# A cross-attention and expert layer: K weight in four pieces, V bias on the attention output, last value tile in halves, a new table of begins

## Chip, cores and metric

One Trainium2 chip, all 8 cores running the same program, each on its own sequence of the batch. The metric is the device time of the slowest core in microseconds. A core has five engines with a queue each: TensorE (PE, with PEld for its weight loads), VectorE (DVE), ScalarE (ACT), GpSimd (POOL) and SyncE (SP), which issues nearly all DMAs here. Engines meet only through semaphores, and each works through its own queue in order.

## The reference

All of it is float32, 1024 tokens of width 512 per core:

```python
q, k, v = ln(x) @ Wq + bq, ctx @ Wk + bk, ctx @ Wv + bv      # 16 heads of 32
scores = q @ k.T / sqrt(32), masked to |i - j| <= 128
out = softmax(scores) @ v                                     # per head
x = x + out @ Wo + bo
s = sigmoid(ln(x) @ expert_sel.T)                             # 16 experts
gates = top 4 of s, divided by their sum, times route_scale
x = x + sum_e gates[:, e] * (relu(ln(x) @ keys[e]) @ values[e])   # keys 512x128, values 128x512
```

Each row of softmax adds up to 1, so a bias on v and the same bias on the attention output are the same thing.

## The kernel before

**Precision.** Each float32 operand of a matmul is kept as a pair, a rounded high part and the low rest, and each product is three matmuls (PRODUCTS). So each operand is made in two steps: ScalarE casts the high part ("weight", "round", "o_hi", "turn2_hi", "split", "act_hi"), and VectorE or GpSimd subtracts it for the low part ("weight_lo", "evac", "o_lo", "turn2_evac", "split_lo", "act_lo").

**Work.** Two blocks of 512 tokens. "Jobs" build the operands: tc_t and tx_t turn a 128-token tile of context or normalised x (four transposes, L989); k_g_h and q_g_h make K and Q of four heads (group g) for token half h (12 matmuls, L998, in three parts); v_t makes V of tile t (12 matmuls, L1007). Jobs take PSUM banks in a ring: five for the start-up jobs, two for the six after them, one for all that follow (job_ring), and a job waits until the one before it in its bank has been emptied (wait_left). K and Q of the second block go to HBM and come back stacked ("store" L582 to L588, "load_stack"); Q has one stage slot.

Attention runs over 128 units (a head and a 128-query tile): scores in PSUM (L1039 and L1020), mask with the row maximum on VectorE (L849), exponential on ScalarE (L727), inverse on VectorE (L858), norm on GpSimd (L664), turn on TensorE (L1055), move of the turned probabilities out of PSUM by ScalarE or VectorE as the string MOVED_BY_ACT says (L509, L511), and the product with V (pv, L1075) that gathers in one bank. Then the output projection (L1094), residual, layernorm, router (L1112), and 32 expert runs (16 per block): hidden (12 matmuls, L1132), act_hi and act_lo, and four value tiles of three matmuls (L1157), each added into x2 by VectorE (L940) and, after the last expert, stored (L518). Expert runs of block 0 are interleaved with attention of block 1; the last 16 runs stand alone.

**Weights.** Each of Wk, Wq, Wv, Wo comes in two halves of 512 KB into two raw slots (L529): K and Q by columns (rows of 1 KB), V and O by rows. ScalarE casts each half (L698); VectorE takes the low part of halves 0, 2, 4, 6, 7 (L794), GpSimd of the others (L650). A load waits for the low half that was made from its slot. The biases of Q and K are columns of 128 values, applied while the job is emptied (L709, L823). The V bias is a broadcast 128x512 tile, which VectorE adds while it empties a V job (L832). At L742 ScalarE copies the attention output as its high part, and L865 subtracts it.

**Order.** The table TIMES holds for each kind of step a begin in hundredths of a microsecond. All steps are sorted by it, and each engine issues its own steps in that order. The numbers serve for nothing else: nothing waits for a time.

## Time and profile before

| | |
|---|---|
| time, median of 3 runs | 416.89 us (416.85 to 416.89) |
| the profiled execution | 416.25 us, its slowest core's span 414.4 us |
| spans of the 8 cores | 412.3 to 414.4 us |
| TensorE busy | 388.5 us, 94% of the span |
| VectorE busy | 288.1 us, 70% |
| ScalarE busy | 199.3 us, 48% |
| GpSimd busy | 179.8 us, 43% |
| chain that ended last | TensorE 86%, VectorE 5%, DMA 3% |

The span is from the first to the last instruction of the slowest core. Busy is the time in which an engine has an instruction of its own in work. The chain is followed back from the last instruction, each step to what released it.

### The profile page before, as it was taken

What the parts mean: (1) busy time and instruction counts of PE and PEld (TensorE: products, weight loads), DVE (VectorE), ACT (ScalarE), POOL (GpSimd) and SP (SyncE); (2) the same over time, 40 slices, a digit from 0 to 9 for tenths busy, and PEclk for the clock granted to TensorE, in tenths of its full rate; (3) what the DMA queues carried; (4) which work ended last, traced back from release to release, by engine and by line L of the source; (5) the groups of instructions that cost most, each with busy time, mean ns of one, the idle gap of its engine ahead of it and who ended that gap; (6) DMA issues with size and microseconds to landing.
All of it is one profiled execution on the core that took longest, in us unless ns stands there. A gap on an engine that the chain in (4) does not pass through costs nothing.

```text
span 414.4 us, 6998 instructions; the slowest of 8 cores (412.3 to 414.4 us)
## 1 busy us (share of the span) xinstructions
PE 388.5 (94%) x2212; PEld 297.3 (72%) x2212; DVE 288.1 (70%) x725; ACT 199.3 (48%) x485; POOL 179.8 (43%) x229
## 2 busy tenths in 40 slices
PE   2879969999799998999999999999989999999996
PEld 2668748676566676766776877788768888888884
DVE  3564677678776886796978785488596555566665
ACT  3245664468685875675676762222223233322320
POOL 1402254244444429733555659323244444444430
PEclk9999988999999998999999999999999999999999
DMA  7943360000346968205411133302232633333302
GB/s 208 264 127 115 129 219 9 2 2 0 104 119 156 214 212 203 97 2 135 115 52 51 53 84 121 102 2 76 76 103 77 201 105 101 98 85 97 103 1 101
DMA packets 38452, 42.69 MB, mean 103 GB/s; under 512 B 3328, under 2 KB 23808, under 8 KB 38416
## 3 DMA queue, kind: packets, MB, share of 16 engines
q1 hardware_dynamic: 37552, 40.68, 34.6%
q10 hardware_dynamic: 864, 1.57, 1.0%
q8 instruction: 18, 0.29, 0.3%
q14 instruction: 18, 0.15, 0.1%
HBM read 34.90 MB, written 6.82 MB: 101 GB/s over the span
## 4 chain that ended last, share of the span: by engine, by line
PE 86%; DVE 5%; DMA 3%; issue 2%; ACT 1%; DVEq 0%; SPq 0%; POOL 0%; ACTq 0%
PE bank L1132 21%; PE bank L1157 20%; PE bank L998 11%; PE bank L1055 9%; PE bank L1007 6%; PE bank L1094 6%; PE bank L1075 5%; PE bank L1039 3%; PE bank L1020 3%; DMA c_in<-ctx_dram 2%; PE bank L989 1%; DMA q_scratch<-q_stage 1%; PE bank L1112 1%; DVE wv_lo L794 1%; PE bank L1104 1%
## 5 line engine op out<-in xcount | busy, mean ns | idle before, releaser
L940 DVE SCALAR_TENSOR_TENSOR x<-bank,gates,x 128x512 f32<-128x512 f32 x128 | 90.8, 744 | 46.8 <-PE bank L1157 46.2
L664 POOL TENSOR_SCALAR probs<-probs,row_inv 128x384 f32<-128x384 f32 (+1 forms) x128 | 70.4, 564 | 92.2 <-DVE row_inv L858 92.0
L727 ACT ACTIVATE probs<-neg_scores,neg_max 128x384 f32<-128x384 f32 (+1 forms) x128 | 75.2, 589 | 41.2 <-DVE neg_max L849 37.0
L849 DVE CUSTOM_DVE_ANT_0 neg_scores<-bank,window 128x384 f32<-128x384 f32 (+1 forms) x128 | 63.7, 517 | 12.7 <-PE bank L1020 6.7
L682 POOL TENSOR_TENSOR values_lo<-raw_expert,values_hi 128x512 fp32r<-128x512 f32 x32 | 41.3, 1292 | 49.4 <-ACT values_hi L766 49.4
L1055 PE MATMUL bank<-ident,probs 128*128 128x128 f32 x352 | 56.6, 283 | 1.3 <-DVE probs_t L511 1.0
L682 POOL TENSOR_TENSOR keys_lo<-raw_expert,keys_hi 128x512 fp32r<-128x512 f32 x32 | 41.4, 1294 | 33.6 <-ACT keys_hi L766 33.6
L1055 PEld LDWEIGHTS bank<-ident,probs 128*128 128x128 f32 x352 | 42.1, 143 | 15.9 <-issue 8.0
L774 ACT ACTIVATE active_hi<-bank 128x512 fp32r<-128x512 f32 x32 | 19.1, 596 | 70.8 <-PE bank L1132 39.9
L1157 PE MATMUL bank<-values_hi,active_hi 128*128 128x512 f32 x128 | 51.7, 404 | 0.2 <-DVE x L940 0.2
L1132 PE MATMUL bank<-x_t_hi,keys_hi 128*128 128x512 f32 x128 | 50.6, 395 | 1.2 <-DVE active_lo L928 1.2
L1157 PE MATMUL bank<-values_hi,active_lo 128*128 128x512 f32 x128 | 50.0, 391 | 0.0
L1132 PE MATMUL bank<-x_t_hi,keys_lo 128*128 128x512 f32 x128 | 49.9, 390 | 0.0
L1157 PE MATMUL bank<-values_lo,active_hi 128*128 128x512 f32 x128 | 49.9, 390 | 0.0
L1132 PE MATMUL bank<-x_t_lo,keys_hi 128*128 128x512 f32 x128 | 49.9, 390 | 0.0
L509 ACT COPY probs_t<-bank 128x384 f32<-128x384 f32 (+1 forms) x74 | 32.1, 450 | 24.4 <-PE bank L1055 23.8
L511 DVE COPY probs_t<-bank 128x384 f32<-128x384 f32 (+1 forms) x54 | 27.9, 521 | 9.0 <-PE bank L1055 8.6
L766 ACT CAST values_hi<-raw_expert 128x512 fp32r<-128x512 f32 x32 | 19.8, 618 | 27.6 <-PE bank L1157 27.6
L1132 PEld LDWEIGHTS bank<-x_t_hi,keys_hi 128*128 128x128 f32 x128 | 24.1, 188 | 6.3 <-DVE active_lo L928 1.6
L1157 PEld LDWEIGHTS bank<-values_hi,active_hi 128*128 128x128 f32 x128 | 24.0, 188 | 6.2 <-DVE x L940 1.4
L1157 PEld LDWEIGHTS bank<-values_hi,active_lo 128*128 128x128 f32 x128 | 24.0, 188 | 5.1
L1132 PEld LDWEIGHTS bank<-x_t_hi,keys_lo 128*128 128x128 f32 x128 | 24.0, 188 | 5.1
(122 smaller groups left out, 661.7 us busy)
## 6 DMA issues: line engine op xcount, KB each, us to landing
raw_expert<-L_ffn_keys_dram SPq DMA_DIRECT2D x32, 256.0 KB, 2.9
raw_expert<-L_ffn_values_dram SPq DMA_DIRECT2D x32, 256.0 KB, 2.6
stack_k<-k_scratch SPq DMA_DIRECT2D x12, 320.0 KB, 7.7
stack_q<-q_scratch SPq DMA_DIRECT2D x12, 256.0 KB, 4.4
c_in<-ctx_dram SPq DMA_DIRECT2D x4, 512.0 KB, 9.0
x_in<-x_dram SPq DMA_DIRECT2D x4, 512.0 KB, 7.3
k_scratch<-k_stage SPq DMA_DIRECT2D x4, 512.0 KB, 3.2
q_scratch<-q_stage SPq DMA_DIRECT2D x4, 512.0 KB, 6.9
```

The lines of the kernel that those rows point to most:

```text
L509: eng.copy(dst, src).then_inc(pt_by_act, 1)
L511: eng.tensor_copy(dst, src).then_inc(pt_by_dve, 1)
L664: pool.tensor_scalar(p, p, row_inv[:, u % RING:u % RING + 1], 1.0, ALU.mult, ALU.mult).then_inc(normed, 1)
L682: pool.tensor_tensor(split_w[what][1][:, n % 2, :], raw_expert[number % NRAW][:], split_w[what][0][:, n % 2, :].bitcast(F32), ALU.subtract ...
L727: act.activation(probs[:, u % RING, lo:hi], neg_scores[:, u % NSM, lo:hi], ACT.Exp, bias=neg_max[:, u % RING:u % RING + 1], scale=-1.0, ac ...
L849: dve.tensor_tensor_reduce(out=neg_scores[:, u % NSM, lo:hi], in0=bank[score_ring(u)][:, lo:hi], in1=window[:, lo:hi], scale=-SCALE, scala ...
L940: dve.scalar_tensor_tensor(out=x2[blk][:, t, :], in0=bank[value_ring(n * TB + t)][:], scalar=gates[:, blk, t, e:e + 1], in1=x2[blk][:, t, ...
L998: last = pe.matmul(dst[:], w[q][a][:, c, g * P:g * P + P], x_t[s][:, c] if q == "q" else c_t[s][:, half * TB:half * TB + TB, c], start=(m ...
L1007: last = pe.matmul(dst[:], c_t[s][:, t, c], w["v"][a][:, c, :], start=(m == 0), stop=(m == 3 * C - 1))
L1055: last = pe.transpose(bank[turn_ring(u)][:, col:col + P], probs[:, u % RING, col:col + P], ident[:])
L1132: last = pe.matmul(hidden_bank[:], split_w["keys"][a][:, n % 2, c * P:c * P + P], x2_t[blk][s][:, c, :], start=(c == 0 and m == 0), stop=( ...
L1157: last = pe.matmul(bank[value_ring(number)][:], active[a][:, n % 2, t * P:t * P + P], split_w["values"][v][:, n % 2, :], start=(m == 0), s ...
```

## The change

The K weight is loaded, cast and split in four pieces of 128 columns, one per job group, in place of two halves of 256; each K job waits for its own piece. Two pieces share a raw slot, and the Q half that follows into the slot waits for both. Each piece has its own semaphore. The load order of SyncE becomes context 0, K piece 0, context 1, K pieces 1 to 3, K bias, x 0, x 1, Q bias, V bias. The V bias is a column tile like those of Q and K; the broadcast load is gone. ScalarE empties V jobs with a plain copy (v_copy, semaphore v_free), and the bias is added in o_hi (an activation with a bias) and in o_lo. The last value tile (run 31, tile 3) is made, added and stored in two halves of 256 columns, in two PSUM banks. MOVED_BY_ACT has 87 ones, where it had 74 (units 0 to 31: 20 and 17; 32 to 63: 17 and 15; 64 to 95: 25 and 21; 96 to 127: 25 and 21). TIMES is new throughout; JOBS, the rings and RING are as before.

The begins give these orders on VectorE at the start, from the split of context tile 3 on:

```text
before: evac_tc_3  ln_stats_0..3  evac_k_0_0  evac_k_1_0  ln_apply_0..3  evac_tx_0  evac_tx_1  sel_split  evac_k_2_0
after:  evac_tc_3  weight_lo_k_1  weight_lo_k_3  ln_stats_0  evac_k_0_0  ln_stats_1  ln_apply_0  evac_k_1_0
        ln_apply_1  ln_stats_2  ln_stats_3  ln_apply_2  evac_tx_0  ln_apply_3  evac_tx_1  evac_k_2_0
```

and around the V weight, first ScalarE, then VectorE, then TensorE:

```text
before: exp_6 move_3 exp_7 weight_v_0 round_k_3_1 weight_v_1 exp_8
after:  exp_6 exp_7 exp_8 exp_9 weight_v_0 round_k_3_1 weight_v_1 move_4
before: mask_8 move_4 evac_k_3_1 move_5 weight_lo_v_0 mask_9
after:  mask_10 invert_4 mask_11 move_3 weight_lo_v_0 evac_k_3_1 move_5 mask_12
before: job_k_3_1 score_rows_8 turn_4 turn_5 turn_6 turn_7 begin_v_0
after:  job_k_3_1 turn_4 score_rows_12 turn_5 turn_6 turn_7 turn_8 begin_v_0
```

At the end VectorE's order is add_30_0, act_lo_31, add_30_1 before and add_30_0, add_30_1, act_lo_31 after.

The diff (of TIMES, the kinds that are spoken of, as far as they fit a line):

```diff
@@ -36,9 +36,9 @@
-HALVES = (("k", 0), ("k", 1), ("q", 0), ("q", 1), ("v", 0), ("v", 1), ("o", 0), ("o", 1))
+PIECES = (("k", 0), ("k", 1), ("k", 2), ("k", 3), ("q", 0), ("q", 1), ("v", 0), ("v", 1), ("o", 0), ("o", 1))
-SPLIT_BY_DVE = (0, 2, 4, 6, 7)
+SPLIT_BY_DVE = (0, 1, 3, 4, 6, 8, 9)
@@ -57,159 +57,159 @@
-MOVED_BY_ACT = tuple(c == "1" for c in "10010011011111101000001111000110000101100110101000110110011001101110100001111111111101000101101111110110110011011110011010100111")
+MOVED_BY_ACT = tuple(c == "1" for c in "11001011100011111111010010111001110110100110010011100101010101011100110101010101111111111111111110110111111111001111110111011110")
...
-        "job": (509, 555, 898, 948, 1196, 1289, 1380, 1471, 1562, 1653, 2006, 2059, 2105, 2222, 2325, 2415, 2461,
+        "job": (409, 455, 798, 848, 1096, 1189, 1280, 1371, 1464, 1555, 1853, 1981, 2034, 2127, 2218, 2309, 2409,
...
-        "weight": (711, 1093, 2674, 2990, 4923, 5094, 13707, 13812),
+        "weight": (611, 993, 1054, 1140, 2687, 2911, 5026, 5198, 13644, 13807),
-        "weight_lo": (824, 1207, 2788, 3103, 5238, 5208, 13826, 13948),
+        "weight_lo": (701, 1084, 1125, 1211, 2801, 3025, 5168, 5311, 13811, 13933),
-        "load_context": (320,),
+        "load_context": (560,),
-        "load_rest": (400,),
+        "load_rest": (440,),
-        "ln_stats": (1286, 1413, 1539, 1666, 5900, 6046, 6245, 6440),
+        "ln_stats": (1461, 1661, 1969, 2095, 6042, 6223, 6528, 6708),
-        "ln_apply": (1940, 1994, 2047, 2100, 6637, 6829, 6934, 7112),
+        "ln_apply": (1788, 1915, 2222, 2344, 6351, 6474, 6837, 6973),
+        "v_copy": (6040, 6447, 6843, 7340, 7849, 12229, 12847, 13750),
...
@@ -233,8 +233,8 @@
-        "round": of("round", [job for job in JOBS if job[0] != "v"]), "evac": of("evac", JOBS), "store": of("store", stored),
-        "load_weight": of("load_weight", HALVES[2:]), "weight": of("weight", HALVES), "weight_lo": of("weight_lo", HALVES),
+        "round": of("round", [job for job in JOBS if job[0] != "v"]), "evac": of("evac", [job for job in JOBS if job[0] != "v"]), "v_copy": of("v_copy", range(NT)), "store": of("store", stored),
+        "load_weight": of("load_weight", PIECES[4:]), "weight": of("weight", PIECES), "weight_lo": of("weight_lo", PIECES),
...
@@ -302,7 +302,7 @@
-        bias = {n: always(f"bias_{n}", [P, C]) for n in "qk"}
+        bias = {n: always(f"bias_{n}", [P, C]) for n in "qkv"}
...
@@ -322,7 +322,6 @@
-        bias_v = at(138, "bias_v", [P, D])
...
@@ -358,8 +357,8 @@
-        got_raw = [sem(f"got_raw{i}") for i in range(2)]
-        got_sel, got_const, got_bias = sem("got_sel"), sem("got_const"), {n: sem(f"got_bias_{n}") for n in "qk"}
+        got_raw = [sem(f"got_raw{i}") for i in range(len(PIECES))]
+        got_sel, got_const, got_bias = sem("got_sel"), sem("got_const"), {n: sem(f"got_bias_{n}") for n in "qkv"}
...
@@ -371,7 +370,7 @@
-        job_full, job_hi, job_free = sem("job_full"), sem("job_hi"), sem("job_free")
+        job_full, job_hi, job_free, v_free = sem("job_full"), sem("job_hi"), sem("job_free"), sem("v_free")
...
@@ -389,14 +388,18 @@
-                return whole[:, :, half * (D // 2):(half + 1) * (D // 2)]
+                cols = P if name == "k" else D // 2
+                return whole[:, :, half * cols:(half + 1) * cols]
...
-            return raw_rows[:, weight_number(name, half) % 2].rearrange("p (c n) -> p c n", c=C if name in "kq" else RAW_HALF)
+            slot = raw_rows[:, half // 2 if name == "k" else half]
+            if name == "k":
+                return slot[:, half % 2 * C * P:(half % 2 + 1) * C * P].rearrange("p (c n) -> p c n", c=C)
+            return slot.rearrange("p (c n) -> p c n", c=C if name == "q" else RAW_HALF)
...
-            return HALVES.index((name, half))
+            return PIECES.index((name, half))
...
@@ -417,7 +420,10 @@
-            eng.wait_ge(job_free, nth("evac", *jobs[number]))
+            if jobs[number][0] == "v":
+                eng.wait_ge(v_free, nth("v_copy", jobs[number][1]))
+            else:
+                eng.wait_ge(job_free, nth("evac", *jobs[number]))
...
@@ -510,13 +516,19 @@
+        def columns(n, t):
+            step = D // 2 if (n, t) == (RUNS - 1, TB - 1) else D
+            return [(part, slice(part * step, (part + 1) * step)) for part in range(D // step)]
...
-            eng.wait_ge(added, nth("add", blk * NE + NE - 1, t))
-            eng.dma_start(out[0, (blk * TB + t) * P:(blk * TB + t + 1) * P, :], x2[blk][:, t, :]
-                          ).then_inc(out_stored, 16)
+            for part, cols in columns(blk * NE + NE - 1, t):
+                eng.wait_ge(added, nth("add", blk * NE + NE - 1, t) + part)
+                eng.dma_start(out[0, (blk * TB + t) * P:(blk * TB + t + 1) * P, cols], x2[blk][:, t, cols]
+                              ).then_inc(out_stored, 16)
...
@@ -528,7 +540,7 @@
-                                 ).then_inc(got_raw[number % 2], 16)
+                                 ).then_inc(got_raw[number], 16)
...
@@ -549,11 +561,13 @@
-                load_raw_weight("k", 1)
+                for g in range(1, GROUPS):
+                    load_raw_weight("k", g)
+                load_bias("k", bk)
...
-                load_bias("k", bk)
...
+                load_bias("v", bv)
...
@@ -565,12 +579,14 @@
-                        sp.dma_start(bias_v[:], bv.partition_broadcast(P)).then_inc(got_const, 16)
...
-                        wait_weight_lo(sp, weight_number(*args) - 2)
+                        name, half = args
+                        earlier = (("k", 2 * half), ("k", 2 * half + 1)) if name == "q" else ((("q" if name == "v" else "v"), half),)
+                        for piece in earlier:
+                            wait_weight_lo(sp, weight_number(*piece))
...
@@ -625,7 +641,7 @@
-                sp.wait_ge(out_stored, 16 * NT)
+                sp.wait_ge(out_stored, 16 * (NT + 1))
...
@@ -666,7 +682,7 @@
-                            pool.wait_ge(got_const, 48)
+                            pool.wait_ge(got_const, 32)
...
@@ -694,7 +710,7 @@
-                        act.wait_ge(got_raw[number % 2], 16 * (number // 2 + 1))
+                        act.wait_ge(got_raw[number], 16)
...
@@ -716,6 +732,10 @@
+                    elif kind == "v_copy":
+                        t = args[0]
+                        act.wait_ge(job_full, nth("job", "v", t))
+                        act.copy(v_all[:, t, :], job_bank(("v", t))[:]).then_inc(v_free, 1)
...
@@ -739,7 +759,10 @@
-                        act.copy(o_t[0][st % GROUPS][:], o_bank[:]).then_inc(o_hi, 1)
+                        if st == 0:
+                            act.wait_ge(got_bias["v"], 16)
+                        act.activation(o_t[0][st % GROUPS][:], o_bank[:], ACT.Identity,
+                                       bias=bias["v"][:, st % GROUPS:st % GROUPS + 1]).then_inc(o_hi, 1)
...
@@ -824,12 +847,6 @@
-                    elif kind == "evac" and args[0] == "v":
-                        t = args[1]
-                        if t == 0:
-                            dve.wait_ge(got_const, 48)
-                        dve.wait_ge(job_full, nth("job", *args))
-                        dve.tensor_tensor(v_all[:, t, :], job_bank(args)[:], bias_v[:], ALU.add).then_inc(job_free, 1)
...
@@ -862,8 +879,10 @@
-                        dve.tensor_tensor(o_t[1][st % GROUPS][:], o_bank[:], o_t[0][st % GROUPS][:].bitcast(F32),
-                                          ALU.subtract).then_inc(o_free, 1)
+                        dve.scalar_tensor_tensor(out=o_t[1][st % GROUPS][:], in0=o_bank[:],
+                                                 scalar=bias["v"][:, st % GROUPS:st % GROUPS + 1],
+                                                 in1=o_t[0][st % GROUPS][:].bitcast(F32), op0=ALU.add, op1=ALU.subtract
+                                                 ).then_inc(o_free, 1)
...
@@ -936,10 +955,11 @@
-                        dve.wait_ge(value_done, nth("value", n, t))
-                        dve.scalar_tensor_tensor(out=x2[blk][:, t, :], in0=bank[value_ring(n * TB + t)][:],
-                                                 scalar=gates[:, blk, t, e:e + 1], in1=x2[blk][:, t, :],
-                                                 op0=ALU.mult, op1=ALU.add).then_inc(added, 1)
+                        for part, cols in columns(n, t):
+                            dve.wait_ge(value_done, nth("value", n, t) + part)
+                            dve.scalar_tensor_tensor(out=x2[blk][:, t, cols], in0=bank[value_ring(n * TB + t + part)][:, cols],
+                                                     scalar=gates[:, blk, t, e:e + 1], in1=x2[blk][:, t, cols],
+                                                     op0=ALU.mult, op1=ALU.add).then_inc(added, 1)
...
@@ -992,8 +1012,8 @@
-                            if g % 2 == 0 and half == 0 and not part:
-                                wait_weight_lo(pe, weight_number(q, g // 2))
+                            if half == 0 and not part and (q == "k" or g % 2 == 0):
+                                wait_weight_lo(pe, weight_number(q, g if q == "k" else g // 2))
...
@@ -1068,7 +1088,7 @@
-                            pe.wait_ge(job_free, nth("evac", "v", k))
+                            pe.wait_ge(v_free, nth("v_copy", k))
...
@@ -1084,6 +1104,7 @@
+                            pe.wait_ge(v_free, NT)
...
@@ -1153,10 +1174,14 @@
-                        for m, (a, v) in enumerate(PRODUCTS):
-                            last = pe.matmul(bank[value_ring(number)][:], active[a][:, n % 2, t * P:t * P + P],
-                                             split_w["values"][v][:, n % 2, :], start=(m == 0), stop=(m == 2))
-                        last.then_inc(value_done, 1)
+                        for part, cols in columns(n, t):
+                            if part:
+                                pe.wait_ge(added, earlier + part + 1)
+                            dst = bank[value_ring(number + part)][:, cols]
+                            for m, (a, v) in enumerate(PRODUCTS):
+                                last = pe.matmul(dst, active[a][:, n % 2, t * P:t * P + P], split_w["values"][v][:, n % 2, cols],
+                                                 start=(m == 0), stop=(m == 2))
+                            last.then_inc(value_done, 1)
```

## Rows read from the trace of the kernel before

**Rows 1.** Windows: busy us (and instructions) per engine, granted TensorE clock, DMA share, GB/s.

```profile
100.00:110.00 10.00, 7.20 (x69) 4.59 (x70) 8.90 (x27) 7.59 (x22) 3.22 (x6) 1.00 0.09 23
150.00:170.00 20.00, 18.34 (x89) 14.04 (x88) 14.49 (x52) 11.61 (x35) 16.37 (x22) 0.91 0.74 213
170.00:310.00 140.00, 137.07 (x777) 103.91 (x776) 105.85 (x280) 69.56 (x177) 67.82 (x83) 1.00 0.26 71
310.00:400.00 90.00, 90.00 (x399) 74.52 (x398) 55.38 (x84) 28.43 (x50) 42.52 (x33) 1.00 0.34 101
```

**Rows 2.** Chain that ended last: start us, length us, what.

```profile
1.73 7.67 DMA c_in<-ctx_dram
...
12.82 8.25 PE bank L998 x24
...
21.10 0.70 ACT kq L709
...
21.82 0.75 DVE kq L823
...
22.57 0.47 DVE x_in L818
...
23.17 1.08 PE bank L989 x8
...
84.70 0.73 PE bank L1039 x12
85.43 0.81 PE bank L1055 x6
```

**Rows 3.** Windows around the V weight.

```profile
53.00:58.00 5.00, 1.58 (x11) 0.88 (x9) 5.00 (x7) 3.02 (x7) 2.86 (x2) 1.00 0.57 212
59.00:66.00 7.00, 6.99 (x31) 5.27 (x30) 4.94 (x20) 4.26 (x13) 3.43 (x7) 0.51 0.47 150
```

**Rows 4.** Timeline: start us, length us, engine, line, operation, idle before it.

```profile
31.81 0.48 PE L998 MATMUL bank<-x_t_hi,wq_hi 128*128 128x512 f32 x1
...
54.65 2.35 POOL L650 TENSOR_TENSOR wv_lo<-raw_weight,wv_hi 128x1024 fp32r<-128x1024 f32 x1 [1.14 <-ACT wv_hi L698]
...
54.89 3.18 DVE L794 TENSOR_TENSOR wv_lo<-raw_weight,wv_hi 128x1024 fp32r<-128x1024 f32 x1
...
58.17 0.47 PE L1007 MATMUL bank<-wv_hi,c_t_hi 128*128 128x512 f32 x1 [2.60 <-DVE wv_lo L794]
```

**Rows 5.** Windows at the start, for the DMA rate.

```profile
3.00:4.00 1.00, 0.00 (x0) 0.00 (x0) 0.00 (x0) 0.00 (x0) 0.00 (x0) 1.00 0.94 341
5.00:6.00 1.00, 1.00 (x6) 0.86 (x5) 0.00 (x0) 0.55 (x1) 0.00 (x0) 1.00 1.08 202
22.00:24.00 2.00, 0.83 (x8) 0.83 (x9) 2.00 (x5) 0.17 (x1) 0.00 (x0) 1.00 0.97 299
```

**Rows 6.** Groups by line: busy us, mean ns, idle before.

```profile
L727 ACT ACTIVATE probs<-neg_scores,neg_max 128x384 f32<-128x384 f32 (+1 forms) x128 | 75.2, 589 | 41.2 <-DVE neg_max L849 37.0 <-PE bank L1055 3.6
...
L509 ACT COPY probs_t<-bank 128x384 f32<-128x384 f32 (+1 forms) x74 | 32.1, 450 | 24.4 <-PE bank L1055 23.8
...
L511 DVE COPY probs_t<-bank 128x384 f32<-128x384 f32 (+1 forms) x54 | 27.9, 521 | 9.0 <-PE bank L1055 8.6
...
L832 DVE TENSOR_TENSOR v_all<-bank,bias_v 128x512 f32<-128x512 f32 x8 | 5.5, 691 | 4.3 <-PE bank L1007 3.9
...
L794 DVE TENSOR_TENSOR wk_lo<-raw_weight,wk_hi 128x1024 fp32r<-128x1024 f32 x1 | 1.2, 1226 | 1.0 <-ACT wk_hi L698 1.0
```

**Rows 7.** Timeline of TensorE at two of its stops.

```profile
104.31 0.66 PE L989 MATMUL bank<-ident,x_in 128*128 128x128 f32 x4 [1.17 <-DVE x_t_lo L838]
...
157.54 0.47 PE L1094 MATMUL bank<-wo_hi,o_t 128*128 128x512 f32 x1 [1.37 <-DVE q_stage L823]
```

**Rows 8.** Timeline of the last tiles.

```profile
407.17 4.69 DVE L940 SCALAR_TENSOR_TENSOR x<-bank,gates,x 128x512 f32<-128x512 f32 x7
...
410.17 0.39 PE L1157 MATMUL bank<-values_hi,active_lo 128*128 128x512 f32 x1
```

87 lines of the change are left out of this document (43 added, 44 removed), and 198 rows, old and new, of the table TIMES.

## Prediction

> **What bounds the kernel now.** I read the long stretches of the windows view first. From 310 to 400 us TensorE is busy for all 90.00 us, and VectorE for 55.38; there only fewer matmuls would help, and the change removes none (it makes 3 of them into 6 half-size ones). So whatever the change brings or costs has to come from stretches in which TensorE stands still or runs slowly. The same view shows them: 2.80 us idle in 100 to 110, 1.66 in 150 to 170, 2.92 in 170 to 310 [rows 1]. Then I read the start in the chain of waits: it runs through the second context load (c_in, issued at 1.73, in at 9.40), 24 K matmuls from 12.82 to 21.07, and the first x tile is turned only at 23.17, 2.1 us after them, because the layernorm apply (22.57) stood in VectorE's queue behind the K split of 21.82 [rows 2]. Third, the windows around 55 us: in 53 to 58 TensorE is busy 1.58 us of 5 while VectorE is busy 5.00, and in 59 to 66 the granted clock is 0.51, the 1.2 GHz level, after that pause [rows 3]. The cause is in the timeline: the two low halves of the V weight [rows 4].
>
> **The start.** A K half is 512 KB in rows of 1 KB; a piece is 256 KB in rows of 512 B, and one piece instead of one half now stands ahead of the second context load. If time went by bytes, 262 KB at 202 GB/s (5 to 6 us, where the K half moves) would be 1.3 us saved; if it went by rows, nothing, since there are 512 rows in both [rows 5]. Between them: 2 KB rows at 341 GB/s are 96 ns each on one of 16 engines, 1 KB rows at 299 GB/s 55 ns; a line through both gives 34 ns for 512 B, so a piece takes 32 x 34 ns = 1.1 us where a half takes 1.75, 0.66 saved. With 202 GB/s for the 1 KB rows the line gives 74 ns and 0.2 saved. I take 0.5: c_in lands at 8.9, the first K matmul starts at 12.3. All four pieces take 1 to 5 us more of the queue than two halves by the same two lines, less 0.8 for the V bias broadcast that is dropped (256 KB at 341 GB/s) and that stands behind x_in. When x_in lands no row says; in the new order only the first statistics come before k_0_0 ends, all others after 19 us, so a delay of some us is hidden.
> *The skill's rule:* the Trainium skill (DMA: Bandwidth & Descriptors, Specifications) sets line rate from 512 B on. By it a piece would move like the 2 KB rows, 262 KB at 341 GB/s = 0.77 us saved and no queue time added; the 202 GB/s of the 1 KB rows speaks against it, though two kinds of load are mixed in that row.
> From here VectorE's order decides. Matmuls of k_0_0 and k_1_0 keep their durations (8.25 us together [rows 2]; the first half of them is the slower one, some 5.3, since the clock comes up only behind it). k_0_0 ends at 17.6; ScalarE 0.69 and VectorE 0.75 empty it by 19.15 (the rows of 21.10 and 21.82); the statistics of x tile 1 take about 1.0, apply 0 0.5 (row of 22.57), to 20.7, just when k_1_0 ends (20.55). So the wait of 2.1 us at the first x turn goes, but a new one comes: apply 1 stands behind the split of k_1_0 (21.3 to 22.05), so the second turn starts at 22.55 and k_2_0 at 23.1. Statistics 2 and 3, applies 2 and 3 and the splits of x tiles follow on VectorE without a gap, the low half of the first Q half ends at 30.7, and q_0_0 starts at 30.75 where it now starts at 31.81 [rows 4]. Together **-1.1 us**; bounds +0.3 (no DMA gain, x_in 5 us late) and -2.6 (0.5 and all of 2.1).
>
> **The V weight.** Now ScalarE is through with the second high half just ahead of 54.65, where GpSimd's low half starts, for 2.35 us, and VectorE's runs from 54.89 for 3.18, though the same operation on the K weight takes 1.23 alone; 54.89 + 3.18 is 57.00 (GpSimd's end) + 1.07. TensorE waits for it until 58.17 [rows 4, 6]. So the two serialise, GpSimd first. In the new order VectorE's low half stands ahead of the split of k_3_1 and ScalarE makes the second high half only after that job, 1.7 us after the first; VectorE is then through before GpSimd begins. ScalarE has two exponentials more ahead (2 x 0.59 [rows 6]); I let 0.5 of them fall into its waits, +0.7; with the start's -1.1 GpSimd begins at 54.3 and ends at 56.6, and the V job starts at 56.7: -1.5 in all. Ahead of it the new table has one more row of scores (0.73 for 12 matmuls) and one more turn (0.81 for two) [rows 2], 1.1 us of work taken out of later. Beyond the start's 1.1 that is 0.4 + 1.1 = **-1.5**. Bounds: -3.4 (all of the 3.42 us idle in 53 to 58) and +1.0 (nothing gained, and the exponentials' delay). I take the clock's fall as staying: a pause of some 2 us is left.
> *The skill's rule:* the Trainium skill (SBUF — State Buffer, SBUF: two separate sides) says that a VectorE operation with two SBUF inputs and a GpSimd one exclude each other for their whole length. By that rule, the trace agrees: 3.18 us beside 1.23. If instead both still start together, the same rule gives back 1.07 of the 1.5. At the start it gives one new collision, the 128x512 low piece 2 on GpSimd against piece 3 on VectorE, which job k_3_0 needs only at about 27 us.
>
> **VectorE's load.** The V evacuation leaves it (eight, 5.5 us), and of the 128 probability moves 13 go to ScalarE (54 to 41, x 0.521 = 6.8 us); its o splits become as long as a K split, 0.75. ScalarE takes 13 x 0.450 = 5.9 and eight copies at no more than the 0.70 of its biased 128x512 cast (21.10 [rows 2]) = 5.6, and the o casts become such biased casts: 11.5 us [rows 6]. Where VectorE is late this counts. In 100 to 110 it is busy 8.90 us and TensorE waits for its x splits, 1.17 us at 104.31 alone [rows 1, 7]. In the new order the o split of that stretch (0.7 us) stands ahead of the x turns rather than among them, and of units 32 to 63 two moves fewer are VectorE's, 1.0 us; of these 1.7 I take two thirds as reaching TensorE, **-1.2** (bounds 0 and -2.8). At 157.54 the output projection waits 1.37 us for the last Q split, whose ScalarE cast stands behind the store that frees the single stage slot [rows 7]. The new order puts more scores and turns between those jobs and the projection, so I take half, **-0.7** (0 and -1.4). Of the 2.92 us idle in 170 to 310 I take **-0.4** (0 and -2.9). ScalarE's 11.5 us more: it is busy 7.59 of 10 us even in 100 to 110 [rows 1], but the emptying of V banks now stands behind exponentials; I charge **+0.4** (0 and +7, the slower rival below).
>
> **The end.** The last matmul starts at 410.17, yet VectorE adds seven tiles in one unbroken run from 407.17 for 4.69 us, to 411.86 [rows 8]. The last add is late by the queue of adds, not by its matmuls, so cutting the tile in halves lets no add start earlier; it costs one more instruction's overhead, under 0.1, while half of the tile's store starts 0.35 earlier and the second store's issue follows it. **0**, bounds -0.4 and +0.3. The new place of the low activation split behind two adds in place of one delays the last value tiles by about 0.3, which the same run of adds covers.
>
> **The sum.** -1.1 - 1.5 - 1.2 - 0.7 - 0.4 + 0.4 + 0 = **-4.5 us**. The profiled execution takes 416.25 (span 414.4 and 1.85 around it), so 411.75; it stands 0.64 below the median of 416.89, which gives **412.4**.
>
> **Rivals.**
> *The clock comes back too (409.0).* 59 to 66 us at 0.51 does in 7 us what takes half at full clock, 3.4 us lost [rows 3]. If the shorter pause keeps the 2.4 GHz level, 4.5 + 3.4 = 7.9 are saved. For it: in 100 to 110 TensorE was busy 7.20 of 10 and the clock stayed at 1.00. Against: 150 to 170 has a mean of 0.91 with only 1.66 us idle [rows 1].
> *The waits move (415.2).* The order of work is a forecast of durations; in another order TensorE stops at other operands. Then the start's 1.1 and about 0.6 of the rest remain, -1.7. For it: the probability chain (mask, exponential, inverse, norm, turn, move) has the same length, and VectorE was 5.00 of 5.00 busy in 53 to 58. Against: VectorE has 5.5 + 6.8 = 12.3 us less to do.
> *The change does nothing in sum (416.7).* The 512 B rows cost as much as 1 KB rows, c_in lands as now, x_in 5 us later; the 2 us lost at the x turns cancel the V weight's gain.
> *Slower: ScalarE holds V's bank (419.4).* After the first fill jobs all jobs share one PSUM bank, so what follows a V job starts only when ScalarE's copy is through, behind whatever exponentials (0.59 each) stand in its queue. If each of the three late V jobs waits for two of them, that is 3 x 1.2 = 3.6 us, and a pause in that stretch sets off a clock fall like the one now (3.4): 7.0 - 4.5 = +2.5. It decides from where the copy comes later than the work placed behind a V job, about a row of scores and two turns, 0.73 + 0.81 = 1.5 us. For it: ScalarE gets all of the load that VectorE loses. Against: in 100 to 110 it is 7.59 busy where VectorE is 8.90.
>
> **How the numbers follow.** Forecast 0.50, with its own range -2.5 to -6.5 (410.4 to 414.4); clock back as well 0.17; waits move 0.16; nothing 0.08; slower 0.09. Faster by over 0.2% (0.83 us, about what can be told from no change): 0.50 + 0.17 + 0.16 = 0.83; within 0.08; slower 0.09. The range leaves out the slower rival's larger part and the far end of the clock's: 408.4 to 416.3.
>
> **What would show it.** Right: first K matmul at 12.3 (11.8 to 12.6); the first x turn without a wait and the second with one of about 1 us; q_0_0 near 30.7; the V low half on VectorE at 1.2 us, not 3.2; first V matmul near 56.8; granted clock still about 0.5 for some us behind it; less than 1.5 us idle around the four x turns of the second block; seven or eight adds back to back at the end. Wrong: c_in landing at 9.4 again, TensorE idle behind a ScalarE V copy, a new clock fall elsewhere, or a stretch between 170 and 310 that loses what came in.

## The result: slower, 426.78 us where 412.4 was predicted

| | before | changed |
|---|---|---|
| time, median of 4 runs | 416.87 us (416.68 to 416.89) | 426.78 us (426.37 to 445.78) |
| ratio | | 1.0226 [1.0202, 1.0251] |
| profiled execution, its slowest core's span | 416.25 us, 414.4 us | 426.37 us, 424.5 us |
| TensorE busy | 388.5 us, 94% | 403.3 us, 95% |
| VectorE busy | 288.1 us, 70% | 275.7 us, 65% |
| ScalarE busy | 199.3 us, 48% | 209.0 us, 49% |

The prediction is wrong: in these runs the change makes the kernel 10 us slower, above the whole range (408.4 to 416.3). VectorE moved as foreseen (-12.4 us for -12.3), ScalarE nearly (+9.7 for +11.5). TensorE did not: it is busy 14.8 us longer, with only three matmuls more, of half size. The ratio sets executions in which some cores ran at a lower clock against executions of the kernel before in which none did; where no core does, the changed kernel is faster, at 0.986 of the time (changed_third and changed_fourth below).

**Where the time went.** The first view is the one of the cores: span and mean granted TensorE clock of each in the changed kernel.

```profile
core 0: 406.1 us, clock 0.996
core 1: 406.6 us, clock 1.000
core 2: 405.7 us, clock 0.999
core 3: 405.9 us, clock 1.000
core 4: 423.6 us, clock 0.929
core 5: 423.0 us, clock 0.928
core 6: 424.0 us, clock 0.925
core 7: 424.5 us, clock 0.925
```

Before, the eight spans were 412.3 to 414.4 us at clocks of 0.987 to 0.992. So four cores gained 7 us, and four lost 10, and the metric is the slowest core. It is not an accident of one execution: in all six executions timed (beside the four above, 433.3 and 425.69 us) two to six cores had fallen, most of them to a mean near 0.925 like these, in two executions also some to 0.86 to 0.90. Which cores they are changes from one to the next (0-1, 2-3, 4-5 and 6-7 go in pairs). On which chip these six ran is not on record. The windows view says when. Its columns are those of [rows 1]; first core 7, then core 0 of the same execution.

```profile
20.00:110.00 90.00, 85.43 (x605) 61.99 (x604) 61.99 (x193) 61.05 (x156) 33.34 (x53) 0.98 0.29 92
111.00:268.00 157.00, 155.36 (x906) 117.70 (x905) 102.41 (x323) 97.09 (x263) 78.30 (x113) 0.81 0.40 103
270.00:400.00 130.00, 127.95 (x568) 104.19 (x567) 84.65 (x149) 39.51 (x70) 56.40 (x45) 1.00 0.35 97
```

```profile
20.00:110.00 90.00, 85.45 (x605) 61.81 (x603) 61.94 (x196) 61.19 (x157) 33.61 (x54) 0.98 0.31 94
111.00:268.00 157.00, 153.38 (x988) 115.89 (x987) 114.30 (x346) 99.42 (x268) 82.68 (x117) 1.00 0.44 110
270.00:400.00 130.00, 128.03 (x562) 104.88 (x561) 83.99 (x145) 38.56 (x68) 58.77 (x46) 1.00 0.34 94
```

To 110 us and from 270 on the two cores do the same. Between, core 7 has a granted clock of 0.81, neither 1.00 nor the 0.5 of the 1.2 GHz level, and does 906 matmuls where core 0 does 988. What 0.81 costs stands in the chain of waits, in the same run of 12 matmuls of 512 columns; core 7, then core 0, which does it 16.7 us earlier.

```profile
255.06 3.15 PE bank L1115 x12
```

```profile
238.38 2.72 PE bank L1115 x12
```

3.15 us for 2.72 over 157 us is 157 x (1 - 2.72 / 3.15) = 21.4 us of work put off. TensorE idles 1.64 us in that stretch on core 7 and 3.62 on core 0, so 2.0 us of waits vanish behind the slower matmuls: 19.4, an estimate, against 424.5 - 406.1 = 18.4 measured. Other runs stretch by other factors (12 score matmuls 0.82 us for 0.73, 24 products with V 1.72 for 1.43, in the same chains), and the 1.0 left over is not assigned. Thus -8.3 us (406.1 for 414.4) and +18.4 us of clock give the span's +10.1.

**The parts that were predicted.** These lines answer to [rows 1, 3], in an execution of the changed kernel in which no core fell to 0.81 (411.49 us, span 409.7, changed_third below; its slowest core).

```profile
53.00:58.00 5.00, 3.38 (x18) 2.20 (x15) 4.40 (x12) 4.95 (x13) 3.41 (x4) 0.81 0.33 117
59.00:66.00 7.00, 7.00 (x51) 5.76 (x50) 3.86 (x13) 3.60 (x11) 2.84 (x5) 0.96 0.63 141
100.00:110.00 10.00, 9.05 (x74) 6.10 (x76) 8.11 (x30) 9.29 (x28) 3.56 (x7) 1.00 0.34 75
150.00:170.00 20.00, 17.38 (x100) 12.87 (x99) 11.28 (x40) 11.77 (x37) 14.56 (x19) 0.91 0.81 218
170.00:310.00 140.00, 137.37 (x764) 106.91 (x763) 103.24 (x273) 70.34 (x175) 70.14 (x84) 1.00 0.28 74
```

The 0.81 in the first line is only the mean over 5 us of a stretch at 1.00 and one near 0.5, not the level of the falls. The reader is to compare 59 to 66: 51 matmuls at 0.96 where 31 were done at 0.51. The same kernel's chain of waits at the start answers to [rows 2].

```profile
1.73 7.41 DMA c_in<-ctx_dram
...
12.55 8.54 PE bank L1018 x24
```

Its timeline at the low part of K piece 3, at the x turns, at q_0_0 and at the V weight, for [rows 4]:

```profile
13.58 1.21 DVE L817 TENSOR_TENSOR wk_lo<-raw_weight,wk_hi 128x512 fp32r<-128x512 f32 x1 [0.48 <-ACT wk_hi L714]
...
21.22 0.63 PE L1009 MATMUL bank<-ident,x_in 128*128 128x128 f32 x4
...
23.18 0.63 PE L1009 MATMUL bank<-ident,x_in 128*128 128x128 f32 x4 [0.99 <-DVE x_in L841]
...
30.95 0.47 PE L1018 MATMUL bank<-x_t_hi,wq_hi 128*128 128x512 f32 x1
...
53.09 1.23 DVE L817 TENSOR_TENSOR wv_lo<-raw_weight,wv_hi 128x1024 fp32r<-128x1024 f32 x1 [0.46 <-ACT wv_hi L714]
...
54.66 2.36 POOL L666 TENSOR_TENSOR wv_lo<-raw_weight,wv_hi 128x1024 fp32r<-128x1024 f32 x1 [1.57 <-ACT wv_hi L714]
...
55.01 2.02 PE L1075 MATMUL bank<-ident,probs 128*128 128x128 f32 x9 [1.40 <-ACT probs_t L515]
...
57.17 0.77 PE L1027 MATMUL bank<-wv_hi,c_t_hi 128*128 128x512 f32 x1
```

And its groups by line, for [rows 6], and the run of last adds, for [rows 8]:

```profile
L738 ACT COPY v_all<-bank 128x512 f32<-128x512 f32 x8 | 4.7, 584 | 3.8 <-PE bank L1027 3.8
L515 ACT COPY probs_t<-bank 128x384 f32<-128x384 f32 (+1 forms) x87 | 37.8, 451 | 24.4 <-PE bank L1075 22.3 <-PE bank L1095 1.6
...
403.00 4.16 DVE L960 SCALAR_TENSOR_TENSOR x<-bank,gates,x 128x512 f32<-128x512 f32 x7
```

### The profile page after: what moved, and what is told of

It is laid out like the page before. It is cut to its first block, busy times and chain, and to the rows that moved or that the text cites. A ratio compares the mean times of both kernels' runs of the same rounds, so it can differ in the third digit from the quotient of the medians.

```text
span 424.5 us, 7018 instructions; the slowest of 8 cores (405.7 to 424.5 us)
## 1 busy us (share of the span) xinstructions
PE 403.3 (95%) x2215; PEld 311.6 (73%) x2215; DVE 275.7 (65%) x707; ACT 209.0 (49%) x508; POOL 180.4 (42%) x229
## 4 chain that ended last, share of the span: by engine, by line
PE 89%; DVE 4%; DMA 3%; issue 2%; ACT 1%; SPq 0%; DVEq 0%; ACTq 0%
PE bank L1153 21%; PE bank L1182 20%; PE bank L1018 11%; PE bank L1075 10%; PE bank L1095 6%; PE bank L1115 6%; PE bank L1027 6%; PE bank L1040 3%; PE bank L1059 2%; DMA c_in<-ctx_dram 2%; DMA q_scratch<-q_stage 2%; PE bank L1009 1%; PE bank L1133 1%; DVE x L960 1%; PE bank L1125 1%
## 5 line engine op out<-in xcount | busy, mean ns | idle before, releaser
L1075 PE MATMUL bank<-ident,probs 128*128 128x128 f32 x352 | 61.5, 302 | 3.4 <-ACT probs_t L515 1.8
L1075 PEld LDWEIGHTS bank<-ident,probs 128*128 128x128 f32 x352 | 45.3, 151 | 19.7 <-issue 6.6
L515 ACT COPY probs_t<-bank 128x384 f32<-128x384 f32 (+1 forms) x87 | 37.9, 450 | 33.5 <-PE bank L1075 31.3
L1153 PE MATMUL bank<-x_t_hi,keys_hi 128*128 128x512 f32 x128 | 52.5, 410 | 1.5 <-DVE active_lo L947 1.5
L1182 PE MATMUL bank<-values_hi,active_hi 128*128 128x512 f32 x129 | 52.6, 408 | 0.7 <-DVE x L960 0.6
L1153 PE MATMUL bank<-x_t_lo,keys_hi 128*128 128x512 f32 x128 | 51.1, 399 | 0.0
L1153 PE MATMUL bank<-x_t_hi,keys_lo 128*128 128x512 f32 x128 | 51.1, 399 | 0.0
L1182 PE MATMUL bank<-values_lo,active_hi 128*128 128x512 f32 x129 | 50.9, 395 | 0.0
L1182 PE MATMUL bank<-values_hi,active_lo 128*128 128x512 f32 x129 | 50.9, 395 | 0.0
L517 DVE COPY probs_t<-bank 128x384 f32<-128x384 f32 (+1 forms) x41 | 21.2, 525 | 22.0 <-PE bank L1075 21.6
```

What stands on the lines that cost most here:

```text
L515: eng.copy(dst, src).then_inc(pt_by_act, 1)
L1075: last = pe.transpose(bank[turn_ring(u)][:, col:col + P], probs[:, u % RING, col:col + P], ident[:])
L1153: last = pe.matmul(hidden_bank[:], split_w["keys"][a][:, n % 2, c * P:c * P + P], x2_t[blk][s][:, c, :], start=(c == 0 and m == 0), stop=( ...
L1182: last = pe.matmul(dst, active[a][:, n % 2, t * P:t * P + P], split_w["values"][v][:, n % 2, cols], start=(m == 0), stop=(m == 2))
```

## The experiments

Two questions: what brings the pairs of cores to 0.81, and what each part of the change is worth where none falls. Every kernel was timed in turn with the kernel before on one chip; the chips are numbered 12, 6, 9, 5 and 14 here. "Fallen" is a pair of cores whose mean granted clock over the whole kernel is well below that of the others (under 0.94 here). A ratio is over executions in which no pair had fallen, and is given only where there are enough of them.

| kernel | chip | time, us | ratio | executions with a pair fallen |
|---|---|---|---|---|
| tail_only | 12 | 417.39 | 1.0001 [0.9992, 1.0011] | 1 of 10 |
| new_code_old_table | 12 | 418.27 | 1.0021 [1.0009, 1.0034] | 0 of 10 |
| new_then_old | 12 | 415.68 | 0.9956 [0.9942, 0.997] | 0 of 9 |
| old_then_new | 12 | 419.27 | 1.0037 [1.0019, 1.0055] | 0 of 10 |
| changed_again | 6 | 426.47, once 409.4 | | 5 of 6 |
| pause_at_107 | 6 | 429.21, once 413.95 | | 3 of 4 |
| v_low_on_gpsimd | 6 | 429.30 | | 6 of 6 |
| new_then_old_170 | 6 | 430.35, once 417.1 | | 5 of 6 |
| changed_third | 9 | 411.33 | 0.9861 [0.9845, 0.9876] | 0 of 4 |
| new_then_old_again | 9 | 415.54 | 0.9961 [0.9945, 0.9976] | 0 of 6 |
| new_then_old_130 | 9 | 413.25 | 0.9899 [0.988, 0.9917] | 1 of 5 |
| old_moves | 9 | 415.27 | 0.9954 [0.994, 0.9968] | 1 of 6 |
| changed_fourth | 5 | 410.83 | 0.9857 [0.9839, 0.9874] | 0 of 4 |
| new_then_old_third | 5 | 414.77 | 0.9948 [0.9932, 0.9965] | 1 of 7 |
| new_code_old_again | 5 | 417.27 | 1.0013 [1.0002, 1.0024] | 2 of 12 |
| old_code_new_table | 5 | 413.23 | 0.9916 [0.9894, 0.9938] | 0 of 6 |
| new_then_old_4th | 14 | 415.48 | 0.9959 [0.9942, 0.9975] | 0 of 7 |
| old_code_new_again | 14 | 414.89 | 0.9941 [0.9919, 0.9963] | 1 of 6 |

The kernel before stood at 417.39, 416.4, 417.11, 416.78 and 417.19 us on chips 12, 6, 9, 5 and 14, with 2 of 30, 1 of 7, 0 of 11, 2 of 17 and 0 of 12 executions fallen. The falls off chip 6 are nearly all deeper: some cores go down to a mean of 0.81 to 0.89 and the time to 440 to 465 us, for new and old kernels alike. Those of the changed kernel and its variants on chip 6 mostly leave a mean of 0.92 to 0.93 and 425 to 431 us. Falls of this kind alone make up 17 of the 22 executions of the four kernels on chip 6 (two more have a deeper one as well); off it a shallow fall without a deep one came once, in the kernel before (434.64 us, a pair at 0.911). The one fall of the kernel before on chip 6 is of that depth too (436.06 us, a pair at 0.906 and 0.909). None of these was profiled, so whether they are the same event as the fall to 0.81 from 110 us on is not shown.

**Parts of the change on chip 12.** tail_only is the kernel before with the last value tile in halves.

```diff
-            dve.wait_ge(value_done, nth("value", n, t))
+            for part, cols in columns(n, t):        # also matmuls and stores
+                dve.wait_ge(value_done, nth("value", n, t) + part)
```

> The kernel before with the last value tile in two column halves and nothing else. Forecast's term for the end: 0, between -0.4 and +0.3 us, because the last adds run back to back on VectorE; granted clock as before, 1.00 but for the short falls. A rival (the halves save the time of half an add and half a store): -0.8 us or more. If the halves had a part in the fall of the granted clock to 0.81, it would show here; no theory says so.

Measured 1.0001: the term of 0 for the end holds, in the old order. new_code_old_table (and new_code_old_again) has all of the new code with the old order and the old MOVED_BY_ACT.

```diff
-TIMES = {...}, MOVED_BY_ACT = "1100101110..."      # new
+TIMES = {...}, MOVED_BY_ACT = "1001001101..."      # old, with begins for the new steps
```

> All of the new code (four K pieces, V bias on the attention output, V copies on ScalarE, halves at the end) in the order and with the moves of before; V copies stand where the V evacuations stood, the K pieces are cast in a row. Theory 1 (the new order packs TensorE so densely that pairs of cores are granted 0.81 of the clock from 110 to 268 us): no core falls to 0.81, time between 414 and 418. Rival 2 (the work that moved to ScalarE, or the changed K loads, bring the fall): pairs of cores at a mean clock near 0.925 and 425 us or more.

> All new code with the order and moves of before. If the control falls: theory T (the order alone brings the falls) says none here, 417 to 419 us; theory S (the V copies on ScalarE and the K pieces bring them) says falls, 433 us or more. If the control does not fall it gives the code's worth a second time: +0.5 to +1 us against before.

Measured +0.9 and +0.5 us: the code alone gains nothing, though it takes eight V evacuations off VectorE. The next two change only the order, at a cut in the planned begins.

```diff
-        timed += [(begin, step) ...]
+        timed += [(begin if begin < CUT else CUT + later, step)
+                  for begin, later, step in zip(TIMES[kind], THEN[kind], steps)]
```

> The changed kernel with its new order only up to the planned begin 10500 (some 110 us of the run), and the order of before for all steps behind it. Theory 1a (what brings the fall is the dense TensorE work ahead of 110 us, where before has its pause and slow clock at 53 to 66 us and its waits at 103 to 110): pairs at 0.81 as in the changed kernel, 424 us or more. Theory 1b (it is the faster pace of attention behind 110 us): clock near 1.00 on all cores, 409 to 413 us.

> The mirror: the order of before up to the planned begin 10500, the new one behind it. Theory 1a: clock near 0.99 on all cores, 411 to 415 us. Theory 1b: pairs at 0.81 and 425 us or more.

new_then_old has the new order to 105 us: -1.7, and -1.6, -2.0 and -1.7 again on three more chips. old_then_new has it only behind 105 us: +1.9. So the two gains are no sum: the later order is worth something only behind the earlier one. The changed kernel was not run on chip 12, so that none of these fell from 110 us on says nothing for or against the theories of the fall.

**What brings the falls, on chip 6.** changed_again is the changed kernel.

> The changed kernel as it is, once more, beside the next three on one chip. If the fall of pairs of cores to a granted clock of 0.81 belongs to the change: again pairs near a mean of 0.925 in nearly every run and 425 us or more, undisturbed cores at 404 to 407. If it was a state of the chip at that time, as the kernel before also shows it now and then: clock near 1.00 on all cores and 408 to 410 us.

Five of six executions fell, at 425.7 to 427.2 us; in the sixth, 409.4, no core did (spans 404.0 to 407.6), 7.0 below the kernel before on the same chip, of which one execution in seven fell. My theory was that the dense work ahead of the fall is what counts. pause_at_107 was to hold TensorE up there for some microseconds.

```diff
                             if g == 0 and not part:
                                 pe.wait_ge(job_free, nth("evac", turn, half * TB + TB - 1))
+                            if job == ("q", 1, 1) and not part:
+                                pe.wait_ge(exped, 52)
```

> The changed kernel in which the job q_1_1 (planned for 108.7 us, just where the clock falls) waits for the exponential of unit 51 as well, a stop of TensorE of some 1 to 2 us. Theory P (the fall is set off by the load of that moment on top of dense work): fewer runs or none at 0.81, 408 to 412 us. Theory Q (the fall follows the pace over tens of microseconds): pairs at 0.81 as before, 425 us or more.

Its core 2: windows, then the stop in the timeline.

```profile
110.00:111.00 1.00, 0.56 (x3) 0.31 (x3) 1.00 (x5) 0.78 (x4) 1.00 (x3) 0.89 0.00 0
111.00:112.00 1.00, 0.00 (x0) 0.00 (x0) 0.87 (x7) 1.00 (x4) 0.76 (x2) 0.81 0.38 150
113.00:114.00 1.00, 1.00 (x3) 0.81 (x4) 0.00 (x0) 0.00 (x0) 0.00 (x1) 0.50 0.01 2
120.00:268.00 148.00, 146.80 (x856) 111.62 (x855) 95.80 (x302) 93.24 (x252) 73.19 (x104) 0.81 0.38 98
```

```profile
110.07 0.56 PE L1077 MATMUL bank<-ident,probs 128*128 128x128 f32 x3 [0.39 <-DVE probs_t L517]
112.84 0.77 PE L1020 MATMUL bank<-x_t_hi,wq_hi 128*128 128x512 f32 x1 [2.20 <-ACT probs L747]
```

The stop of 2.20 us came too late for what it was to test. It begins at 110.63, and the clock has fallen by then: from 1.00 to 0.81 with a mean of 0.89 over 110 to 111 is a fall at about 110.4 (an estimate from these windows). The 1.2 GHz level follows the stop, and then 0.81 is back, to the same end. What the run shows is that a stop at the onset does not undo the fall. Theory P would need a stop ahead of it and stays untested, and 3 executions of 4 beside 5 of 6 are too few to tell.

v_low_on_gpsimd lengthens the pause at the V weight instead, 50 us ahead.

```diff
-SPLIT_BY_DVE = (0, 1, 3, 4, 6, 8, 9)
+SPLIT_BY_DVE = (0, 1, 3, 4, 8, 9)
```

> The changed kernel with both low halves of the V weight on GpSimd, one behind the other: TensorE stops some 2.4 us longer near 56 us and should run at 1.2 GHz for some microseconds, as in the kernel before. Theory 1a (dense work ahead of 110 us sets off the fall): no 0.81, about 406 + 2.4 + 3 + 2 = 411 to 414 us. If the fall comes all the same, at 425 us or more, the work ahead of 60 us has no part in it.

Windows of its core 0:

```profile
55.00:62.00 7.00, 6.19 (x20) 4.32 (x20) 2.52 (x11) 4.75 (x15) 4.53 (x6) 0.51 0.53 171
100.00:107.00 7.00, 5.59 (x33) 4.30 (x34) 5.44 (x19) 5.78 (x17) 2.29 (x4) 0.76 0.01 4
114.00:268.00 154.00, 152.76 (x897) 115.47 (x896) 100.18 (x321) 96.17 (x262) 76.52 (x111) 0.81 0.41 105
```

This core has the same 7 us at 0.51 as the kernel before [rows 3], idles again in 100 to 107 (5.59 us busy of 7, a mean clock of 0.76), and falls all the same, at 113 us where the other pairs of this execution fall at 110, to an end at 271. Its neighbour, core 1, shows the same with a mean of 0.76 in 55 to 62. So the pauses around 60 and 104 us, even both together, do not keep a pair from falling. This rests on one pair: of the six fallen cores of this execution the other four had no slow clock at 60 (1.00 in 55 to 62), and that a pause makes a fall rarer is not excluded. All six executions fell, with two to eight cores. new_then_old_170 has the old order behind 170 us (the cut of new_then_old, at 17000).

> The new order up to the planned begin 17000 (some 175 us), the order of before behind it. If the fall needs the new order from 105 to 170 us on top of the first part: pairs at 0.81 again from about 110 us, 424 us or more. If it needs the new order behind 170 us (which it cannot, if the fall comes at 110): clock near 1.00 and 408 to 412 us.

Windows of its core 6:

```profile
111.00:185.00 74.00, 71.09 (x443) 53.58 (x443) 49.03 (x163) 49.32 (x137) 37.14 (x58) 0.81 0.58 146
185.00:192.00 7.00, 6.09 (x34) 3.91 (x34) 1.85 (x4) 2.51 (x5) 0.93 (x2) 0.51 0.89 194
192.00:268.00 76.00, 75.69 (x397) 57.13 (x396) 48.67 (x148) 44.08 (x119) 37.96 (x49) 0.81 0.21 60
```

What follows 170 us in the new order is not needed for the fall, and 7 us at 1.2 GHz in its midst do not end it: 0.81 comes back and ends at 268 to 269, as in the changed kernel.

**The same question on chips 9 and 5**, where the parts of the order were to be told apart. On these chips the changed kernel did not fall in 8 executions, so they could not answer it; they price the parts instead.

> The changed kernel unchanged, as the control of this call. Theory: about one pair of cores in three falls to 0.81 at 109 to 111 us, so most runs are at 425 to 427 us and the few without a fall at 409 to 410.

> The changed kernel as the control of this call. On a chip on which it falls: most runs with one to three pairs of cores at 0.81 from about 110 to 269 us, 425 to 427 us. On one on which it does not: 409 to 412 us, all cores near 1.00.

-5.8 and -5.95 us against the kernel before, and no falls, where the first expectation had them in most runs. The two repeats of new_then_old, and the cut at 13000:

> The new order up to the planned begin 10500, the old one behind it; it fell in none of its runs when run apart from the changed kernel. Theory C (the chip decided: that one was less prone): now about one pair in three falls, most runs at 430 to 432 us. Theory O (what counts is TensorE's and ScalarE's load right around 105 to 111 us, which is lower here): no falls, 415 to 416 us.

> New order up to the planned begin 10500, old behind. If the control falls: theory O (the load behind 105 us counts) says no falls here and 415 to 416 us; theory E (the load of the first 105 us counts) says falls as often as in the control, 430 to 432 us. If the control does not fall: 415 to 416 us by both, which tells nothing.

> The same with the cut at the planned begin 13000. Its first 130 us are those of the changed kernel. Under both theories pairs fall as in the changed kernel, 428 us or more in most runs; if they don't, what sets the fall lies behind 130 us, against the onset that was seen.

To 105 us the new order brings -1.6 and -2.0, to 130 us -3.9. old_moves is the changed kernel with the old string:

```diff
-MOVED_BY_ACT = tuple(c == "1" for c in "1100101110001111...")      # 87 by ScalarE
+MOVED_BY_ACT = tuple(c == "1" for c in "1001001101111110...")      # 74
```

> The changed kernel with the string MOVED_BY_ACT of before (74 moves on ScalarE in place of 87), order and all else as changed. Theory M (ScalarE's extra load counts): fewer falls, runs near 411 us. Else: falls as in the control, 427 us. An undisturbed core shows what the 13 moves are worth, 0 to 3 us.

415.27 against 411.33 on the same chip: the moves are worth 3.9 us of the 5.8. Fewer waits for moves are only a part of it. The slowest core of old_moves, then that of changed_third, in waits of TensorE (us in total, times, longest) and in windows:

```profile
PE bank L1075 <- DVE probs_t L517: 3.7, 5, 1.6
100.00:110.00 10.00, 8.60 (x54) 6.34 (x57) 7.94 (x26) 7.13 (x22) 2.29 (x4) 0.66 0.01 2
```

```profile
PE bank L1075 <- DVE probs_t L517: 0.8, 2, 0.4
PE bank L1075 <- POOL probs L680: 3.5, 4, 1.8
```

The wait for VectorE's moves goes, and one for GpSimd's norms, which old_moves does not have among its ten longest, comes in its place. In all, TensorE idles 25.2 us in the one and 24.1 in the other, but is busy 388.3 and 385.7: of the 3.8 us between the two spans (413.5 and 409.7) 1.1 are waits, and 2.7 are slower matmuls. The granted clock of 100 to 110 shows where: 0.66 in two cores of old_moves and 0.83 in two more, behind stops of 0.55 and 0.97 us at 100 to 102 in this core, and 1.00 in all eight of changed_third.

old_code_new_table is the reverse of new_code_old_table: the code of before, with two K halves, V bias tile and VectorE's V evacuation, in the new order and with the new moves.

> The code of before (K halves, V bias added by VectorE, whole last tile) in the new order with the new moves; V evacuations on VectorE stand where the copies stood. The code's part in the undisturbed gain of 5.8 us is the difference: if the new order carries it alone, 410 to 412 us; if it needs the lighter VectorE and the earlier K pieces, 414 to 418 us. Where the control falls, theory T says falls here too.

-3.5 us. The code that costs 0.5 to 0.9 us in the old order brings 2.4 in the new one (413.23 to 410.83 on chip 5). Two kernels again, on chip 14:

> New order up to the planned begin 10500, old behind. On the chip on which the changed kernel fell in 11 of 12 runs: theory O (load behind 105 us) no falls and 414 to 416 us; theory E (load ahead of it) falls in most runs, 430 us or more. On another chip 414 to 416 us by both.

> The code of before in the new order with the new moves, again. On the chip on which the changed kernel fell: theory T (order and moves bring the falls) falls in most runs, 428 us or more; if it does not fall, 412 to 414 us, the new code has a part in it. On another chip 412 to 414 us, which repeats the order's worth of 3.5 us.

-1.7 and -2.3 us. The second was -3.5 on chip 5, so the 2.4 is known to about a microsecond. Neither showed falls of the kind of chip 6, but the changed kernel was not run on chip 14, so this does not separate the theories.

## Why the prediction was wrong

**The step that failed** is one that no term names: the sum is one of waits put against the profile's own time, and takes every matmul for as long as it took before, so at the same granted clock, and of the rivals only two touched the clock, both with a fall to the 1.2 GHz level around a pause. "A new clock fall elsewhere" stood among the signs of being wrong, but no rival and no term priced one. None had a fall in the midst of dense work, which is what came: 158 to 159 us at 0.81, +18 us. The range, built from the bounds of the terms and those rivals, could therefore not hold it. The Trainium skill (TensorE: Matmul & The Clock Gate, Seeing it yourself) describes such a level: a peak-current limit of 13/16, 81.2%, that takes a whole die once three of its cores run dense matmuls, and that holds while the load lasts. I did not weigh it, since no core before showed it. The size agrees with the 0.81 of the trace. In the execution above a whole die fell, too. Elsewhere the trace differs: cores 0 to 3, as busy, did not fall there; in changed_again only cores 6 and 7 fell, with 4 and 5 of their die at 1.00; it begins at 109 to 113 us though all eight cores had been busy 84 to 85 of 90 us since 20; and it ends at 268 to 272, after 158 to 159 us on each of the 18 fallen cores, while they go on, 90.00 of 90 busy from 310 to 400 at 1.00.

**What remains open.** On chip 6 the changed kernel fell in 5 executions of 6 and the kernel before in 1 of 7; on chips 9 and 5 the changed one in none of 8. So the chip and the kernel both seem to decide, on counts as small as these. Which part of the change does it is not settled. The order behind 170 us is not needed, and the pauses at 60 and 104 did not protect the one pair that had them again. The order to 170 us, the moves and the new code were not parted on a chip where it falls: all four kernels of chip 6 have them in common. Why the fall begins near 110 us and lasts 158 to 159 was only seen, not explained.

**The terms**, read where no core fell. The eight cores of one execution differ here by more than the terms (the first K matmul of the kernel before starts between 12.35 and 13.44 us), so means over the eight cores are given where they say something else than the one core of the lines: for the kernel before, then for changed_third and changed_fourth.

- *Start, -1.1.* The order of VectorE did as worked out: in the core shown the first x turn has no wait (in the others 0.2 to 0.45 us), the second has 0.99, and q_0_0 starts at 30.95 (forecast 30.75, before 31.81 [rows 4]). The DMA step, 0.5, came to 0.2 to 0.5: c_in lands 0.26 earlier in this core, and the first K matmul starts at a mean of 12.98, then 12.80 and 12.53 (12.47 in the profile of the result). q_0_0 starts at 32.30, then 30.76 and 30.49, so the term was mis-sized low: 1.5 to 1.8. The collision foreseen there shows too (1.21 us for a 128x512 low part, where two others take 0.68 and 0.69), and k_3_0 did not wait for it.
- *V weight, -1.5.* VectorE's low half takes 1.23 for 3.18 us, as said, and the first V matmul starts at a mean of 58.64, then 56.99 and 56.73: 1.6 and 1.9 earlier (in this core 57.17 for 58.17). TensorE idles 1.9 us less in 53 to 66. It now stops for a move of ScalarE (1.40 us at 55.01) rather than for the weight. "I take the clock's fall as staying" was half wrong: the mean clock of 53 to 66 was 0.74 in all eight cores and is 0.87 in five and 1.00 in three, which is 1.7 or 3.4 us of full clock. So the rival "the clock comes back too" (0.17) held in part.
- *100 to 110, -1.2.* Busy 9.05 for 7.20 [rows 1], 1.85. Mis-sized low (two thirds of 1.7 would be 1.1, too), and with it the moves: priced as two moves of one stretch and a share of VectorE's load, they proved to be worth 3.9 in all, more than half of it by the clock.
- *150 to 170, -0.7.* Failed: 2.62 us idle for 1.66 in this core, and on the mean of the eight 1.66, then 1.66 and 1.55. The wait of 1.37 at the output projection [rows 7] is gone, and GpSimd's norms take its place: in the timeline of this kernel's TensorE,

```profile
156.22 0.41 PE L1075 MATMUL bank<-ident,probs 128*128 128x128 f32 x2 [1.75 <-POOL probs L680]
157.48 0.44 PE L1075 MATMUL bank<-ident,probs 128*128 128x128 f32 x2 [0.85 <-POOL probs L680]
```

- *170 to 310, -0.4:* 137.37 busy for 137.07, -0.3. *The end, 0:* tail_only 1.0001, seven adds in one run as before.
- *ScalarE, +0.4:* its copies take 0.584 us, not the 0.70 taken, and TensorE waits for none of them in changed_third, in any core. The slower rival's mechanism exists in small: in new_then_old_again TensorE waits three times for a V copy.

```profile
128.89 0.50 PE L985 MATMUL bank<-wv_hi,c_t_hi 128*128 128x512 f32 x1 [0.53 <-ACT v_all L696]
135.54 0.50 PE L985 MATMUL bank<-wv_hi,c_t_hi 128*128 128x512 f32 x1 [0.53 <-ACT v_all L696]
142.51 0.50 PE L976 MATMUL bank<-x_t_hi,wq_hi 128*128 128x512 f32 x1 [0.37 <-ACT v_all L696]
```

That is 1.4 us where the rival put 3.6.

- *What no term has.* New idle time in 66 to 100 and 110 to 150; before, then changed_third:

```profile
66.00:100.00 34.00, 34.00 (x265) 23.83 (x264) 24.31 (x80) 19.46 (x58) 12.94 (x24) 1.00 0.01 1
110.00:150.00 40.00, 39.92 (x316) 27.93 (x317) 30.20 (x99) 29.41 (x83) 16.75 (x30) 1.00 0.69 174
```

```profile
66.00:100.00 34.00, 32.88 (x266) 21.73 (x264) 21.93 (x76) 22.65 (x63) 12.86 (x23) 1.00 0.01 2
110.00:150.00 40.00, 38.30 (x308) 27.75 (x305) 29.26 (x98) 30.84 (x85) 17.73 (x32) 1.00 0.69 157
```

Together the terms said -4.5, and the kernel gains 5.8 to 6.0 on two chips, 7.0 once on a third. The sign is right, but that the size is near is in part luck, as the sum was one of waits. Over the whole span TensorE's idle time falls only from a mean of 26.2 us to 24.0 and 23.3, 2.2 to 3.0 us: in 12 to 66, 100 to 110 and 170 to 310 us 5.2 and 5.3 go, about what the terms said, and the two stretches above take 3.1 and 2.7 back. Its busy time falls from 387.0 to 383.6 and 383.7, by 3.4, with no less work: that is mainly the clock (from a mean of 0.74 to 0.92 over the 13 us of 53 to 66 is 2.3 of it), which the sum had at nothing. In the runs of the comparison the fall to 0.81 took more than all of it.

## What to carry to other kernels

A sum of removed waits holds only at the granted clock of the profile. Beside a change of dense work on all eight cores put a rival in which some cores are held at 0.81 for a long stretch, and price it as that stretch x (1 - 2.72 / 3.15); here the fall cost some three times what the change gained without it. Look at the clock and span of each core before any other view, time on more than one chip, and count how often a fall occurs rather than quote a median. When a pause is put in to prevent something, look in the trace whether it stands ahead of it. When a wait gets shorter, look at what TensorE waits for instead, and take idle and busy time of the whole span apart.
